# TensorE's and SyncE's batches written out, another order in the head, and idle matmuls in head and tail

## What was changed

On TensorE and SyncE the loop over batches 1 to 3 is written out in straight code, and SyncE reads all four expert numbers at the start. Before its first product TensorE does eight matmuls on zeros. In the tail it does six matmuls of 512 columns, whose result is not used, ahead of mT. In the head the four sums of fc1 weights for steps 1 and 2 move from GpSimd to VectorE, T2 is made from another tile, and ScalarE's and VectorE's operations stand in another order. Two reloads of fc2 weights and a load of x stand at other places of SyncE's program.

```diff
+HEAD_TILE = {**X_TILE, T2: 0}
+HEAD_SUMS = [T1, T2, T3, T4]
+WARM, FILLS = 8, 6
...
 @block.sync
+            def reload_w2(n):
+                sp.wait_ge(fc2_done, units(0, n, OC, OC))
+                sp.wait_ge(w2_out[n % W2R], 32 * (n // W2R + 1))
+                load_w2(0, n + 4)
...
+                    if n == HC - 2:
+                        reload_w2(12)
...
                 if p == PAIRS - 1:
+
+                    reload_w2(13)
                     load_x(0, 0, 3)
-                    load_x(0, 0, 2)
-                    for n in (12, 13):
-                        sp.wait_ge(fc2_done, units(0, n, OC, OC))
-                        sp.wait_ge(w2_out[n % W2R], 32 * (n // W2R + 1))
-                        load_w2(0, n + 4)
-                if p > 0:
+                elif p > 0:
                     put_w1(p + 1, 2)
                     put_w1(p + 1, 3)
...
+                    if kind == "first" and u == 1:
+                        load_x(0, 0, 2)
+                        put_w1(PAIRS, 2)
+                        put_w1(PAIRS, 3)
...
-            run(sp, part)
+            for b in range(1, NB):
+                experts.append(expert_of(b))
+
+            part("first", 0)
+            for b in range(1, NB):
+                part("loop", b)
+            part("tail", NB)
...
 @block.gpsimd
+            nc.gpsimd.memset(E4[:, 0:CT, :].bitcast(f32), 0.0).then_inc(zeros_done, 1)
...
-            sum_w1(1)
...
-            sum_w1(2)
-            link(nc.gpsimd.memset(E4[:, :, :].bitcast(f32), 0.0))
+            link(nc.gpsimd.memset(E4[:, CT:, :].bitcast(f32), 0.0))
...
 @block.tensor
                     for task, pos in TAIL["p", 0, 0]:
+                        if task[0] == "mT":
+
+                            idle = jb[bank_of(kind, at(kind, "p", ("bc", 1)))]
+                            pe.wait_ge(xfull_done, FULL_BEFORE["bc", 1])
+                            for i in range(FILLS):
+                                nc.tensor.matmul(idle[:, :], W1h[:, 0, :], x1he[:, 0, :], start=True, stop=True)
...
-            run(pe, part)
+            def run_out(part):
+
+                part("first", 0)
+                for b in range(1, NB):
+                    part("loop", b)
+                part("tail", NB)
+
+
+            pe.wait_ge(zeros_done, 1)
+            for i in range(WARM):
+                nc.tensor.matmul(yb[0][:, :], E4[:, 0, :], E4[:, 0:CT, :].rearrange("p c n -> p (c n)"), start=True, stop=True)
+            run_out(part)
...
 @block.scalar
                 if early:
+                    gelu_plain(2)
+                    gelu_plain(3)
                     split_head(T3, 0)
...
                 if early:
+                    split_w2(1)
+                    split_h(b, 1)
                     split_head(T4, 0)
                     split_head(T4, 1)
-                    split_h(b, 1)
-                    split_w2(1)
...
             gelu_plain(1)
+            split_h(0, 0, 1)
             split_head(T2, 0)
             split_head(T2, 1)
-            split_h(0, 0, 1)
-            gelu_plain(2)
-            gelu_plain(3)
...
 @block.vector
                 if kind == "first" and p == 1:
                     add(b, p, 1)
+                    split_w2(1)
+                    split_h(b, 1)
+                    add(b, p, 2)
                     split_head(T4, 0)
                     split_head(T4, 1)
-                    add(b, p, 2)
-                    split_h(b, 1)
-                    split_w2(1)
+                    add(b, p, 3)
                     split_w1(p + 1, 0)
+                    sum_w1(p + 1)
                     split_w2(2 * p)
...
+            def sum_w1(p):
+
+                raw = w1raw[p % 2]
+                dve.wait_ge(w1raw_in[p % 2], 16 * (p // 2 + 1))
+                nc.vector.tensor_tensor(wS[:, 0, :], raw[:, 2, :], raw[:, 3, :], ALU.add).then_inc(w1sum, 1)
+                dve.wait_ge(w1sum, 4 * p + 1 - 4)
+                nc.vector.tensor_tensor(wS[:, 1, :], wS[:, 0, :], raw[:, 0, :], ALU.subtract).then_inc(w1sum, 1)
+                dve.wait_ge(w1sum, 4 * p + 2 - 4)
+                nc.vector.tensor_tensor(wS[:, 2, :], raw[:, 1, :], wS[:, 1, :], ALU.subtract).then_inc(w1sum, 1)
+                dve.wait_ge(w1sum, 4 * p + 3 - 4)
+                nc.vector.tensor_tensor(raw[:, 2, :], raw[:, 0, :], raw[:, 2, :], ALU.subtract).then_inc(w1sum, 1)
...
             split_head(B22, 0)
             split_head(B22, 1)
+            sum_w1(1)
             split_head(T1, 0)
             split_head(T1, 1)
             split_w1(1, 0)
             split_w1(1, 1)
-            sum_head(T3, 0)
-            sum_head(T3, 1)
             sum_head(T2, 0)
             sum_head(T2, 1)
             split_w2(0)
+            split_h(0, 0)
             split_head(T2, 0)
             split_head(T2, 1)
-            split_h(0, 0)
+            sum_head(T3, 0)
+            sum_head(T3, 1)
+            split_w1(1, 2)
+            split_w1(1, 3)
             split_head(T3, 0)
             split_head(T3, 1)
-            split_w1(1, 2)
-            split_w1(1, 3)
             sum_head(T4, 0)
             sum_head(T4, 1)
```

More of the change, by code:

```diff
@@ L283, in build @@
         out_put = [sem(f"out_put{i}") for i in range(OUTS)]
+        zeros_done = sem("zeros_done")
         const_done, mask_done = sem("const_done"), sem("mask_done")
@@ L438, in expert_of, with first_step @@
                 return sp.value_load(batch_of(tok_e, b).rearrange("(o n) -> o n", o=1), min_val=0, max_val=exp_w.shape[0] - 1)
-            def first_step(p, e, e1):
+            def reload_w2(n):
+                sp.wait_ge(fc2_done, units(0, n, OC, OC))
+                sp.wait_ge(w2_out[n % W2R], 32 * (n // W2R + 1))
+                load_w2(0, n + 4)
+            def first_step(p):
+                e, e1 = experts[0], experts[1]
                 if p + 2 <= PAIRS:
@@ L471, in first_step, with loop_step @@
                 if p == PAIRS - 1:
+                    reload_w2(13)
                     load_x(0, 0, 3)
-                    load_x(0, 0, 2)
-                    for n in (12, 13):
-                        sp.wait_ge(fc2_done, units(0, n, OC, OC))
-                        sp.wait_ge(w2_out[n % W2R], 32 * (n // W2R + 1))
-                        load_w2(0, n + 4)
-                if p > 0:
+                elif p > 0:
                     put_w1(p + 1, 2)
                     put_w1(p + 1, 3)
-            def loop_step(b, p, e1):
+            def loop_step(b, p):
+                e1 = experts[(b + 1) % NB]
                 load_w1(b, p, 0)
@@ L541, in second_half @@
                     load_w2(b + (n + 4) // UNITS, (n + 4) % UNITS)
-                load_ex(b + 1, 0, expert_of((b + 2) % NB))
+                    if kind == "first" and u == 1:
+                        load_x(0, 0, 2)
+                        put_w1(PAIRS, 2)
+                        put_w1(PAIRS, 3)
+                load_ex(b + 1, 0, experts[(b + 2) % NB])
             def part(kind, b):
@@ L547, in part @@
                     return
-                e1 = expert_of((b + 1) % NB)
                 for p in range(PAIRS):
                     if kind == "first":
-                        first_step(p, e, e1)
+                        first_step(p)
                     else:
-                        loop_step(b, p, e1)
+                        loop_step(b, p)
                 second_half(kind, b)
@@ L576, in _ @@
             load_x_head(3, 1)
-            e = expert_of(0)
+            experts = [expert_of(0)]
             for n in range(4):
-                load_w2raw(n, e)
-            run(sp, part)
+                load_w2raw(n, experts[0])
+            for b in range(1, NB):
[4 more added lines that the diff above has]
+            part("tail", NB)
             for i in range(OUTS):
@@ L1105, in step @@
                 gelu(b, p, 2)
-                if kind == "first":
+                if kind == "first" and not early:
                     split_w1(p + 1, 1)
@@ L1111, in step @@
                 gelu(b, p, 4)
+                if early:
+                    split_w1(p + 1, 1)
+                    split_w2(2 * p + 1)
                 split_h(b, 2 * p)
@@ L1134, in split_head @@
                 if x_ in (B11, B21, B22):
-                    act.wait_ge(landed[X_TILE[x_]], 16)
+                    act.wait_ge(landed[HEAD_TILE[x_]], 16)
                 else:
-                    act.wait_ge(hsum, X_SUMS.index(x_) * KH + k + 1)
-                hi(xch[:, x_, k, :], src[X_TILE[x_]]).then_inc(xhi, 1)
+                    act.wait_ge(hsum, HEAD_SUMS.index(x_) * KH + k + 1)
+                hi(xch[:, x_, k, :], src[HEAD_TILE[x_]]).then_inc(xhi, 1)
             def split_b12(k):
@@ L1388, in step @@
                 tasks(1)
-                add(b, p, 3)
+                if kind == "loop" or p > 1:
+                    add(b, p, 3)
                 if kind == "first":
@@ L1418, in split_head @@
                 dve.wait_ge(xhi, HEAD_SPLITS.index((x_, k)) + 1)
```

(8 more changed lines are left out.)

## What the kernel has to compute

```python
h = gelu(einsum('bnd,hd->bnh', x, fc1_w) + fc1_b)              # 2048 hidden
shared = einsum('bnh,sh->bns', h, fc2_w) + fc2_b               # 384 columns
expert_x = einsum('bnh,bph->bnp', h, experts_w[indices]) + be  # 128 columns
x = x + concatenate([shared, expert_x], -1)

attn_in = tanh(einsum('bsd,da->bsa', x, W1) + b1)
scores = einsum('bsa,a->bs', attn_in, v)
p = softmax(where(mask(type), scores[:, None, :], -1e30), -1)
pooled = einsum('bjl,bld->bjd', p, x) / cnt
x = x + pooled
```

## The kernel as it stood

| what | value |
|---|---|
| median of 3 runs | 798.64 us (798.34 to 799.05) |
| the profiled execution's own time | 799.31 us |
| its span in the trace | 797.6 us |
| mean granted TensorE clock | 0.994 |
| TensorE matmuls busy | 775.4 us (97%), 3526 instructions |
| TensorE weight loads busy | 633.4 us (79%) |
| VectorE busy | 402.9 us (51%) |
| ScalarE busy | 380.0 us (48%) |
| GpSimd busy | 111.8 us (14%) |
| chain that ended last | TensorE 92%, VectorE 4%, DMA 1%, issue 1% |

### Profiler output for the unedited kernel

One profiled execution on the slowest core, in us unless ns is written; L12 is line 12 of the kernel. 1 busy time (PEld: TensorE's weight loads), 2 busy tenths in 40 slices (PEclk: granted clock), 3 DMA queues, 4 the chain that ended last, 5 costly groups with the idle time before them and its releaser, 6 DMA issues.

```text
span 797.6 us, 12351 instructions
## 1 busy us (share of the span) xinstructions
PE 775.4 (97%) x3526; PEld 633.4 (79%) x3526; DVE 402.9 (51%) x703; ACT 380.0 (48%) x641; POOL 111.8 (14%) x157
## 2 busy tenths in 40 slices
PE   7899999999999999999999999999999999999987
PEld 5688887788878888887888888888788888888866
DVE  6855576563444332754435333286254433246666
ACT  6755664453545423543445622446254552344542
POOL 3462230400000121300000022040000002204000
PEclk9999999999999999999999999999999999999998
DMA  7599898777864568867676556886596556687722
GB/s 260 175 363 319 307 355 274 233 216 216 262 200 146 173 185 270 260 210 217 220 220 204 148 192 202 279 253 189 170 303 203 166 165 209 213 284 220 224 72 106
DMA packets 130731, 177.11 MB, mean 222 GB/s; under 512 B 10064, under 2 KB 97632, under 8 KB 130656
## 3 DMA queue, kind: packets, MB, share of 16 engines
q1 hardware_dynamic: 130496, 176.20, 70.0%
q0 software_dynamic: 160, 0.01, 0.1%
HBM read 136.33 MB, written 39.85 MB: 221 GB/s over the span
## 4 chain that ended last, share of the span: by engine, by line
PE 92%; DVE 4%; DMA 1%; issue 1%; SPq 1%; ACT 0%; DVEq 0%; ACTq 0%
PE y L713 14%; PE y L715 14%; PE y L714 14%; PE hA L713 7%; PE hA L714 7%; PE hA L715 7%; PE hF L713 5%; PE hF L714 5%; PE hF L715 5%; PE j L806 2%; DVE xcl L1176 1%; PE j L814 1%; PE j L783 1%; PE j L785 1%; PE j L782 1%
## 5 line engine op out<-in xcount | busy, mean ns | idle before, releaser
L713 PE MATMUL y<-hs,w2c 128*128 128x512 f32 x512 | 202.2, 395 | 3.9 <-DVE w2c L1176 1.4
L715 PE MATMUL y<-hs,w2c 128*128 128x512 f32 x512 | 199.6, 390 | 0.0
L714 PE MATMUL y<-hs,w2c 128*128 128x512 f32 x512 | 199.3, 389 | 0.0
L713 PEld LDWEIGHTS y<-hs,w2c 128*128 128x128 f32 x512 | 96.1, 188 | 27.1 <-DVE hs L1176 4.6
L715 PEld LDWEIGHTS y<-hs,w2c 128*128 128x128 f32 x512 | 96.1, 188 | 20.5
L714 PEld LDWEIGHTS y<-hs,w2c 128*128 128x128 f32 x512 | 96.2, 188 | 19.2
L713 PE MATMUL hA<-xch,w1c 128*128 128x512 f32 x252 | 100.4, 398 | 10.0 <-DVE w1c L1176 6.2
L714 PE MATMUL hA<-xcl,w1c 128*128 128x512 f32 x252 | 98.7, 391 | 0.0
L715 PE MATMUL hA<-xch,w1c 128*128 128x512 f32 x252 | 98.6, 391 | 0.0
L703 POOL TENSOR_TENSOR x1T<-x1T,xnl 128x512 f32<-128x512 f32 x24 | 30.9, 1292 | 439.1 <-DVE x1T L1302 439.1
L971 ACT ACTIVATE hst<-hst,bcol 128x512 f32<-128x512 f32 x62 | 43.7, 721 | 87.4 <-DVE hst L1356 87.4
(11 more groups left out here) (266 smaller groups left out, 1095.5 us busy)
## 6 DMA issues: line engine op xcount, KB each, us to landing
w2c<-w2s SPq DMA_DIRECT2D x114, 384.0 KB, 3.5
w1c<-w1s SPq DMA_DIRECT2D x24, 768.0 KB, 4.5
w2c<-exs SPq DMA_DIRECT2D x114, 128.0 KB, 3.9
w1c<-w1s SPq DMA_DIRECT2D x48, 256.0 KB, 3.3
w1c<-w1s SPq DMA_DIRECT2D x24, 512.0 KB, 4.6
x1T<-in_x SPq DMA_DIRECT2D x32, 256.0 KB, 5.5
w1s<-w1c SPq DMA_DIRECT2D x8, 768.0 KB, 4.1
w2s<-w2c SPq DMA_DIRECT2D x16, 384.0 KB, 4.9
```

Source lines behind the costliest of these rows:

```text
L713: nc.tensor.matmul(ps, ah, bh, start=first, stop=False, skip_group_check=onto)
L714: nc.tensor.matmul(ps, ah, bl, start=False, stop=False, skip_group_check=onto)
L715: return nc.tensor.matmul(ps, al, bh, start=False, stop=last, skip_group_check=onto)
```

## Forecast, written ahead of the run

TensorE, busy for 97% of the span, was taken to bound the kernel. Jumps 3.2 + reloads 0.6 + tail 2.2 + head 1.0 = 7.0 us, from 798.6 to 791.6 us, range 788.5 to 795.0 us.

## Measured

The edit saved 1.3% of the run time.

The changed kernel takes 788.19 us (median of 4 runs, 787.62 to 789.04), the kernel before 798.49 us in the runs beside it (797.85 to 799.05). The ratio is 0.9866 (95% interval 0.9845 to 0.9886): 10.3 us faster, 1.3%. The forecast was 791.6 us with a range from 788.5 us. The profiled execution is the slowest of the four, 789.04 us.

What follows compares the result with a forecast made beforehand.

Steps and rivals of the forecast that it cites:

- the four places: Terms of the forecast's sum: batch boundaries 3.2 us, earlier fc2 reloads 0.6 us, tail 2.2 us, head 1.0 us.
- Back jumps: TensorE's two jumps to the loop start: written-out batches win nearly all of the 3.2 us without a releaser.
- Middle of the first batch: Earlier reloads of fc2 weights win a further 0.6 us of TensorE's waiting there.
- the one wait for a transfer: TensorE's wait at the middle of the first batch, 0.6 us, to be won by earlier fc2 weight reloads.
- Head: Start of the kernel: chain runs through VectorE; sums cost 1.4 us, w2c and idle GpSimd stand against; counted 1.0 us.
- 1.4 us for four sums taken over from GpSimd: Head: VectorE's added weight sums, four times about 0.34 us, priced from its operation on as many columns.
- The 1.4 us wait for w2c: Head: TensorE's wait that the new order brings forward, set against the 1.4 us of VectorE's added sums.
- The warm-up matmuls: Head: eight matmuls shorten the first products, but the chain there runs through VectorE; no size of their own.
- Tail: After the row maxima: six idle matmuls hold the clock up, worth 2.8 us on TensorE, of which 2.2 us counted.
- 1.7 us for the sums: Tail: about eight matmuls of the sums, 0.43 us each, would take half at the full clock.
- 1.1 us for the broadcasts: Tail: eight transposes taking 1.94 us against 0.87 us in a loop batch would take half at full clock.
- The rival: Straight code adds instruction waits of 1.6 us, sums delay head 1.4 us: about 804 us; slower by over 0.2%: 0.04.

## Afterwards

### Why the prediction was right in kind and too small in size

The direction was right and each of the four places won, but the kernel gained 10.3 us and not 7.0 us, to 788.19 us, 0.3 us below the range. The main cause of the outcome is that TensorE no longer stands still at the two jumps back to the loop's start and at the middle of the first batch: 3.8 + 2.3 = 6.1 us of the 10.3 us. With TensorE's loop put back alone the two batches with a jump took 3.83 us longer, and with the old order of SyncE's loads put back alone the first batch took 2.28 us longer. The rest is 2.6 us in the head and 1.6 us in the tail. The forecast fell short by 1.7 us in the middle of the first batch, 1.6 us in the head and 0.6 us at the jumps, and was 0.6 us too high in the tail; that the total came so near to the range is in part luck.

- **Back jumps, forecast 3.2 us, measured 3.8 us: right, a little small.** With TensorE's loop put back alone, the two batches with a jump took 193.65 and 193.04 us against 191.4 us, and two waits without a releaser (1.95 and 1.32 us) were back. The forecast's sum took only the idle time, 1.57 and 1.63 us. It left out that matmuls in a row overlap (they take 0.39 us each and start 0.23 us apart), that this overlap is lost at a wait, and that the first one behind it takes 0.49 us. The forecast priced TensorE's jump alone. With SyncE's loop put back alone 1.4 us was lost: behind its jump and the reading of the expert numbers that the loop does there, SyncE issued the next batch's first fc1 weights 22.7 us behind the scores of batch 1 instead of 14.1 us, and TensorE waited 0.86 us for weights. The Trainium skill, "Runtime: NRT & Kernel Launch", section "Instruction fetch mechanics", says that a taken jump whose target lies outside the instructions at hand has to fetch them before work goes on. The traces agree with it by a count: a queue of instructions moved 35 packets in the two kernels in which TensorE loops and 29 in the six in which it does not. That the waits are for these packets is not shown.
- **Middle of the first batch, forecast 0.6 us, measured 2.3 us: this step failed.** The prediction said that the first batch shows no wait without a releaser in its steady part, and counted "the one wait for a transfer". The list of waits of the kernel before had another one beside it, 1.2 us on the same fc2 matmuls with "issue" for a releaser, and the prediction left it out. With the old order of SyncE's loads put back alone, both waits were back (1.17 and 0.60 us) and the stretch was 2.28 us longer. The load was issued behind two loads of x at 128.26 us, weights took 4.5 us to land (median), and TensorE started at 132.73 us. So a wait that the profile gives to "issue" was a wait for a transfer, and moving the load ahead removed it. The rest of the 2.3 us, some 0.25 us behind each wait, is the lost overlap of matmuls again.
- **Head, forecast 1.0 us, measured 2.6 us in the profiled execution, by the start of the last product of step 1: this step failed too, by its sizes.** Counted from ScalarE's split of the second x tile it was 3.7 to 4.1 us in four other runs with the same head. The prediction charged VectorE 1.4 us for four sums taken over from GpSimd, and gave no number to what GpSimd's work had cost VectorE. In the kernel before, VectorE's subtractions took 1.23 us instead of 0.69 us while GpSimd added. With the sums put back on GpSimd alone they took 1.23 us again, and the head was 1.0 to 1.5 us longer than in five other runs with the new order (in the profile of the changed kernel itself, where the first products ran at half speed, the head was only 0.25 us shorter). The four sums cost VectorE 1.7 us (14.21 to 15.92 us) and not 1.4 us: the row of 0.34 us that the price came from is the time until the next operation starts, and the sums, each of which needs the one before, start 0.45 us apart. Even so the move wins. The Trainium skill, "SBUF — State Buffer", section "Who interferes with whom", says that a VectorE instruction with two inputs in SBUF contends with a GpSimd instruction that reads SBUF. The traces agree: 1.23 us beside GpSimd's additions and 0.68 us without them. With the sums back on GpSimd the head is still 29.27 - 26.64 = 2.6 us shorter than in the kernel before; that is put down to the new order, the other tile for T2 and the warm-up together, by subtraction, and the order was not run alone. The 1.4 us wait for w2c, which the prediction set against the sums, stays away with the sums back on GpSimd, so it went with that order and not with the sums.
- **The warm-up matmuls: right that they hardly count.** The prediction said that the head's chain runs through VectorE. Without the warm-up the head ended 25.68 us after ScalarE's split of the second x tile, against 25.16 to 25.59 us in four runs that kept it and the rest of the head: at most 0.1 to 0.5 us, within what one head differs from the next. They don't even keep the clock up safely: in the changed kernel's own profile, with the warm-up, eight of the first matmuls, up to 11.3 us, still ran at half speed, behind a wait of 1.54 us, and the head took 26.39 us.
- **Tail, forecast 2.2 us, measured 1.6 us: mechanism right, size too large.** With the six idle matmuls the granted clock stays at 1.00 from the maxima to the pooled rows, and the broadcasts take 1.06 us instead of 1.94 us. Without them the clock fell to 0.50, the broadcasts took 1.57 us and the tail was 0.88 us longer. The forecast's 1.7 us for the sums came out: from the first to the matmul behind the last it took 3.75 us instead of 5.38 us. Its 1.1 us for the broadcasts was mis-sized: the first sum starts 1.19 us behind the first broadcast instead of 1.59 us, so 0.4 us was won, and 0.3 us was lost again ahead of the pooled rows, where TensorE waits for VectorE's split of the first exponentials. The other 0.75 us of the tail's gain did not depend on the idle matmuls in this run: without them the clock was low for some 3.5 us, in the kernel before for some 6.8 us (by stretches of 1 and 2 us). Why the low stretch differs was not tried, so how much the idle matmuls are worth in every execution stays open, between some 0.6 and 1.6 us.
- **The rival (straight code makes TensorE wait for its instructions) did not come true:** the written-out kernel has one wait without a releaser, of 0.3 us, and that one ends with ScalarE's split of the matmul's operand.

### What to carry to other kernels

Compare a steady stretch between the same landmarks in both traces first; here 191.4 us stood in both, so the gain had to lie elsewhere. Take idle matmuls out of TensorE's busy time before comparing it. A wait of TensorE that the profile gives to "issue" can be the cost of a jump, a load that was issued too late or a split on ScalarE; look at what the waiting matmul reads and when that was loaded or written, before leaving it out of a sum. When work moves from GpSimd to VectorE, price also what VectorE's instructions lost beside it, and when one engine's loop is written out, write out the queue that feeds it too.

### What the runs showed of the hardware

- VectorE's subtraction of 128x512 from two tiles in SBUF took 1.23 us while GpSimd added two tiles, and 0.68 us without that.
- Not every jump costs TensorE the same: 1.95 and 1.32 us of idle time in one execution, 1.57 and 1.63 us in another.
- With a loop the instruction queues moved more packets than with straight code: 35 on one with TensorE's loop and 29 without, 40 on the other with SyncE's loop and 30 or 31 without.
- Behind its jump SyncE issued nothing for 3.3 us, more than TensorE's 1.3 to 2.0 us, and the two batches with a jump took no longer for it as long as TensorE jumped too.
- Eight matmuls ahead of the real work (3.5 to 3.8 us) did not secure the clock: behind a following wait of 1.54 us the matmuls took 0.63 us, behind waits of 0.62 to 1.18 us in five other executions they took 0.39 to 0.40 us from the second one on.
- The profile's clock does not show every slow start: in the kernel before, the first matmuls, up to 12.4 us, took 0.63 us each where it reads 1.00; in the changed kernel matmuls of 0.63 us stand where it reads 0.50.
